# Macaron layer on eight cores: the second FFN's first mix and the last scores moved, and one row maximum for four heads

### What does this kernel compute?

```python
x = x + 0.5 * ffn(layernorm(x))
x = x + attn(layernorm(x))
x = x + 0.5 * ffn(layernorm(x))

def ffn(x):
    x_prev = shift_by_one_row(x)
    xr = mu_r * x + (1 - mu_r) * x_prev
    xk = mu_k * x + (1 - mu_k) * x_prev
    r = sigmoid(xr @ W_r.T)
    return r * (square(relu(xk @ W_k.T)) @ W_v.T)

def attn(x):            # 16 heads of 64, RoPE on q and k
    q, k, v = split(x @ Wqkv + bqkv)
    scores = rope(q) @ rope(k).T / 8      # a window of 128 rows to each side
    return softmax(scores + mask) @ v @ Wo + bo
```

### What does the change do?

- The scores of the last two groups (n = 66 and 67) move from slots 78 and 79 to slots 80 and 81; their weighted sums, and the transposition of the last attention tile, move with them, and the units of slots 80 and 81 rotate over three banks.
- The transposing loads and the mix of the second FFN's first pair are a slot earlier (difference, scaling, sum for the keys at slots 67, 68 and 69); its second half (`scale_r`, `add_r`) and parts of the second pair's mix move by one slot.
- One row-maximum instruction covers the four heads of a group; each exponential waits for it.
- In the last stage the squares go from VectorE to ScalarE, each behind its ReLU.

```diff
 def group(p, s):
-    n = 8 * p + s - 12
+    i = 8 * p + s
+    n = i - 12 if i < 78 else (i - 14 if i >= 80 else -1)
     return (n // 4 + 1, n % 4) if 0 <= n < 68 else None
...
-                rotate(key, every if 8 * p + s < 12 else (three if p < 10 else seven))
+                rotate(key, every if 8 * p + s < 12 else (three if 8 * p + s < 82 else seven))
...
-                if s == 3 and 1 <= 2 * p - 3 <= 17:
+                if s == (3 if p < 10 else 5) and 1 <= 2 * p - 3 <= 17:
                     attn_t(2 * p - 3)
...
-                if (p, s) in ((8, 2), (8, 3)):
-                    tr("c", s)
+                if (p, s) == (8, 2):
+                    tr("c", 2)
+                    tr("c", 3)
...
-                a.wait_ge(S["rowmax"], 2 * n + j // 2 + 1)
+                a.wait_ge(S["rowmax"], n + 1)
                 a.activation(P[n % 2][:, 384 * j:384 * (j + 1)], pb[j][:, 0:384], AF.Exp,
                              bias=nmx[:, i:i + 1]).then_inc(S[f"ev{j}"], 1)
...
         for p in range(3, LAST + 1):
-            relu("c", p, 0)
-            relu("c", p, 1)
+            for u in range(2):
+                relu("c", p, u)
+                square("c", p, u)
             if p < LAST:
                 apply("c", 2 * p + 2)
                 apply("c", 2 * p + 3)
-            relu("c", p, 2)
-            relu("c", p, 3)
+            for u in range(2, 4):
+                relu("c", p, u)
+                square("c", p, u)
...
         def maxima(r, g):
             n = 4 * (r - 1) + g
-            for b in range(2):
-                for j in (2 * b, 2 * b + 1):
-                    v.wait_ge(*full(("S", r, g, j)))
-                v.tensor_reduce(nmx[:, 4 * (n % 2) + 2 * b:4 * (n % 2) + 2 * b + 2],
-                                AP(psum, 1024 * b, [[4096, 128], [512, 2], [1, 384]]), AX.X, ALU.max,
-                                negate=True).then_inc(S["rowmax"], 1)
+            for j in range(4):
+                v.wait_ge(*full(("S", r, g, j)))
+            v.tensor_reduce(nmx[:, 4 * (n % 2):4 * (n % 2) + 4], AP(psum, 0, [[4096, 128], [512, 4], [1, 384]]), AX.X,
+                            ALU.max, negate=True).then_inc(S["rowmax"], 1)
...
+                if (p, s) == (8, 3):
+                    mix_d("c", 1)
                 if (p, s) == (8, 4):
-                    mix_d("c", 1)
+                    scale_k("c", 1)
                 if (p, s) == (8, 5):
-                    scale_k("c", 1)
-                if (p, s) == (8, 6):
                     add_k("c", 1)
-                if (p, s) == (8, 7):
+                if (p, s) == (9, 0):
                     scale_r("c", 1)
-                if (p, s) == (9, 0):
+                if (p, s) == (9, 1):
                     add_r("c", 1)
-                if (p, s) == (9, 1):
+                if (p, s) == (9, 2):
                     mix_d("c", 2)
...
                 if (p, s) == (9, 7):
                     gate("c", 1, 1, 1)
+                    scale_r("c", 2)
                 if (p, s) == (10, 0):
-                    scale_r("c", 2)
-                if (p, s) == (10, 1):
                     add_r("c", 2)
...
-            for u in range(4):
-                square("c", p, u)
             if p < LAST:
                 mix_d("c", p + 1)
```

### What did one profiled run look like?

The page is one execution under the profiler, slowest core; times in us unless marked ns, Lnnn a source line. Parts: engine busy times, 40 slices in busy tenths (PEclk is TensorE's granted clock), DMA queues, the critical chain, the costliest instruction groups (busy, mean ns, idle before and its releaser), DMA issues.

```text
span 781.5 us, 17773 instructions; the slowest of 8 cores (769.6 to 781.5 us)
## 1 busy us (share of the span) xinstructions
PE 703.9 (90%) x5586; PEld 424.0 (54%) x5586; DVE 572.0 (73%) x1162; ACT 376.2 (48%) x691; POOL 299.3 (38%) x360
## 2 busy tenths in 40 slices
PE   1779989999999988989998989999796899999997
PEld 0654455655557665556555556655442545556553
DVE  3672978999735477879887977888986574778774
ACT  3435164455435665576767666656452313322231
POOL 3410142123211395787887887596400001111010
PEclk9989999999999999999999999999897999999999
DMA  9997189998783167997978797989697627323422
GB/s 180 200 171 110 56 251 214 198 230 196 164 159 86 37 104 139 137 191 163 194 159 194 159 181 158 168 148 195 162 212 129 195 46 216 108 97 120 128 53 90
DMA packets 206569, 119.13 MB, mean 152 GB/s; under 512 B 174224, under 2 KB 189072, under 8 KB 206480
## 3 DMA queue, kind: packets, MB, share of 16 engines
q1 hardware_dynamic: 190464, 103.07, 57.7%
q0 software_dynamic: 16016, 14.94, 14.5%
HBM read 57.40 MB, written 32.77 MB: 115 GB/s over the span
## 4 chain that ended last, share of the span: by engine, by line
PE 47%; DVE 21%; issue 11%; DMA 10%; ACT 4%; POOL 3%; SPq 2%; DVEq 1%; ACTq 0%; POOLq 0%
PE psum L1201 11%; PE psum L1155 7%; PE psum L1167 7%; PE psum L1214 6%; PE psum L1179 6%; DVE psum L901 3%; PE psum L1193 3%; DVE nmx L1008 3%; PE psum L1245 3%; PE psum L1262 3%; ACT P L699 2%; DMA wk<-wk 2%; DMA PT<-P 2%; DMA lnfc<-ltc 2%; DVE xkc L860 2%
## 5 line engine op out<-in xcount | busy, mean ns | idle before, releaser
L699 ACT ACTIVATE P<-psum,nmx 128x384 bf16<-128x384 f32 x272 | 136.2, 584 | 125.2 <-DVE nmx L1008 115.7
L271 POOL TENSOR_SCALAR mv<-mv 128x1 f32<-128x1 f32 x53 | 14.6, 275 | 351.0 <-DVE mv L805 247.6
L1008 DVE TENSOR_REDUCE nmx<-psum 128x2 f32<-128x768 f32 x136 | 123.4, 948 | 23.2 <-PE psum L1245 22.9
L331 POOL TENSOR_TENSOR rt<-raw,cosr 128x512 f16<-128x512 f16 x60 | 74.7, 1245 | 67.0 <-ACT raw L672 60.0
L1017 DVE TENSOR_TENSOR P<-P,masks 128x1024 bf16<-128x1024 bf16 x68 | 66.9, 984 | 29.9 <-ACT P L699 29.3
L1155 PE MATMUL psum<-xka,wk 128*128 128x256 f16 x576 | 68.9, 282 | 15.1 <-DVE xka L867 12.0
L334 POOL TENSOR_TENSOR rt<-raw,sinr 128x512 f16<-128x512 f16 x60 | 75.8, 1264 | 0.0
L1155 PEld LDWEIGHTS psum<-xka,wk 128*128 128x128 f16 x576 | 58.0, 101 | 25.8 <-issue 16.0
L1179 PE MATMUL psum<-wv,kfa 128*128 128x512 f16 x288 | 65.0, 386 | 4.4 <-ACT kfa L647 4.4
L672 ACT ACTIVATE raw<-psum,qkb_sb 128x256 f16<-128x256 f32 (+1 forms) x144 | 58.5, 484 | 21.2 <-PE psum L1201 20.9
L1214 PE MATMUL psum<-wo,atfm 128*128 128x512 f16 x272 | 67.7, 394 | 0.0
(11 more groups left out here) (98 smaller groups left out, 1011.5 us busy)
## 6 DMA issues: line engine op xcount, KB each, us to landing
xa<-x SPq DMA_DIRECT2D x18, 512.0 KB, 9.4
x<-xa SPq DMA_DIRECT2D x17, 512.0 KB, 3.9
xp<-x SPq DMA_DIRECT2D x17, 512.0 KB, 4.4
x<-xp SPq DMA_DIRECT2D x17, 512.0 KB, 3.6
xc<-x SPq DMA_DIRECT2D x16, 512.0 KB, 4.4
out<-xc SPq DMA_DIRECT2D x15, 512.0 KB, 2.6
ln<-l2t SPq DMA_DIRECT2D x18, 256.0 KB, 5.2
wk<-wk POOLq DMA_DIRECT2D x4, 512.0 KB, 19.3
```

The costliest lines, as they stand in the source:

```text
L331: g.tensor_tensor(AP(rt[0], ofs, tok(1)), AP(src, ofs, tok(1)), AP(cosr, 256 * tab + ofs, [[512, 128], [0, 2], [1, 128 * n]]), ALU.mult)
L699: a.activation(P[n % 2][:, 384 * j:384 * (j + 1)], pb[j][:, 0:384], AF.Exp, bias=nmx[:, i:i + 1]).then_inc(S[f"ev{j}"], 1)
L1008: v.tensor_reduce(nmx[:, 4 * (n % 2) + 2 * b:4 * (n % 2) + 2 * b + 2], AP(psum, 1024 * b, [[4096, 128], [512, 2], [1, 384]]), AX.X, ALU.ma ...
```

### How long did it take before?

| | before |
|---|---|
| time, median of 2 runs | 791.01 us (782.36 and 799.67) |
| time of the profiled execution | 783.13 us |
| its span, slowest core | 781.5 us (cores from 769.6) |
| granted TensorE clock of the cores | 0.973 to 0.980 |
| busy: TensorE, VectorE, ScalarE, GpSimd | 90%, 73%, 48%, 38% |
| TensorE busy, 262 to 545 us (attention) | 266.2 of 283 us, clock 0.98 |
| TensorE busy, 545 to 620 us (end of attention) | 58.3 of 75 us, clock 0.86 |
| TensorE busy, 655 to 781 us (second FFN) | 114.4 of 126 us, clock 1.00 |

### What did the forecast say?

The prediction took TensorE as busy nearly all the time in attention, with 0.64 us of slack before scores wait for exponentials. It summed 782.5 + 20 - 13 + 1 to about 790 us, range 770 to 806 us.

### What happened to the run time?

Slower: a run takes 3.2% more time than it did.

The changed kernel takes 808.66 us (median of 11 executions) against 784.48 us (median of 10 of the kernel before on the same chip). The ratio is 1.032, with a 95% interval of 1.029 to 1.034: the change costs some 24 us.

What follows compares the result with a forecast made beforehand.

Steps and rivals of the forecast that it cites:

- later exponentials: Attention slots: with one maximum over four heads the first exponential starts some 0.8 us later; 20 us lost in all.
- the end of attention: Last attention slots: first mix's scaling about 5 us, sooner gates about 5 us, matmuls at lower clock about 3 us; 13 us won.
- the squares: Last stage: squares come about 0.8 us later on ScalarE than on VectorE, mostly hidden by the next pairs; 1 us lost.
- The loss per slot: Attention slots: the 0.64 us of slack is gone; 0.35 us lost in each of some 57 slots.
- the size of the chain from one group's scores to the next: Attention slot, scores to scores: 0.67 + 1.85 + 2.00 + 0.1, about 4.6 us, where the slot had 4.36 us.
- GpSimd's stretching of VectorE's work: Attention slots: where GpSimd stretches VectorE's work the loss is larger; no separate size given, within the 0.35 us a slot.
- the strongest way to be wrong: Attention: VectorE's other work already fills the wait for exponentials, the long maximum costs nothing: 769 us; no separate chance given.
- The win at the first mix: End of attention: scaling of 6.16 us, done a slot earlier, meets less RoPE on GpSimd; about 5 us won.
- The win at the two slots without scores: End of attention: gates come sooner, against waits of 3.94 and 2.89 us, about 5 us; about 3 us more from lower-clock matmuls.

### Why was the prediction right or wrong?

The prediction was 790 us: 782.5 us, plus 20 us for later exponentials, less 13 us for the end of attention, plus 1 us for the squares. The measured 808.66 us lies past its range. The direction of every large term but one was right; the sum failed because the loss was taken too small and a win was counted that is not there.

The times of single runs that follow are mean spans of single cores, which lie 5 to 8 us under the time of the slowest core; the kernel before has 776.9 or 776.6 us by them.

The main cause of the outcome is the row maximum over four heads. It makes every exponential of a group wait for all four heads: they start 1.85 us after the maximum begins, where the first two heads' could start after 1.05 us. With this alone in the kernel before, the cores took 804.2 us in place of 776.9 us, 27.3 us more. With the two old maxima kept and only the wait drawn out to the end of the second, they took 803.9 us, 27.0 us more. With the two maxima put back into the changed kernel they took 776.9 us, as before the change. So it is the wait, not the length of the instruction and not the moved work.

**The loss per slot was mis-sized: 0.35 us forecast, 0.44 us measured (24.9 us over the first 56 slots, where the prediction took 20 us for 57).** The mechanism was named rightly, 0.8 us of delay against 0.64 us of slack, but the step that failed is the size of the chain from one group's scores to the next, put at 0.67 + 1.85 + 2.00 + 0.1, about 4.6 us, against 4.36 us of a slot before. Even in the 22 of 56 slots where nothing stretches it, it takes 4.77 to 4.80 us: the maximum starts 0.79 us after the scores, no longer 0.67 us, since it must now wait for four heads and not for two, and the next scores start 0.14 us behind the exponentials. For GpSimd's stretching of VectorE's work the prediction added about 0.1 us, taken from no row; it did not follow VectorE's part of the round. Before each maximum VectorE must mask the group before, and the mask waits for the same exponentials. In the plain slots the mask (0.67 to 0.81 us) is done just before the scores are. Where it is stretched beside GpSimd (1.17 to 1.54 us) the maximum waits for VectorE, and a slot is 5.15 us or more; where the sum of an output projection stands before the maximum too, 5.75 to 5.88 us. The 15 slots of the one kind and the 12 of the other lost 19 of the 24.9 us. On average a slot took 4.88 us before and 5.33 us after. The plain chain with the exponentials 0.8 us earlier is some 3.9 us, under the 4.36 us that TensorE's own work takes, which is why such slots of the kernel before did not show it as a wait.

**VectorE's other work did not hide it.** That was the strongest way to be wrong that the prediction gave. Such work does sit in the gap (sums and statistics behind the maximum), but in most slots only the normalisation, about 1 us, is there to fill 2 us. TensorE's busy time between 300 and 540 us fell from 229.5 to 212.2 us.

**The win at the first mix was right.** About 5 us were forecast. With the mixes' move alone the stretch around it fell from 16.7 to 12.0 us and the cores ended 3.9 us earlier. In the kernel before five of the eight scalings took 1.15 to 1.19 us and three 0.27 to 0.28 us (6.16 us in all); each of the five started 0.05 to 0.08 us behind the start of an instruction of GpSimd's RoPE, which takes 1.15 us, and ended just behind it. In the changed kernel, ahead of the RoPE, each took 0.28 us (1.65 us in all, as they overlap). The Trainium skill, "SBUF — State Buffer", section "Who interferes with whom", says that VectorE and GpSimd share a pair of ports under an exclusive lock, which a `tensor_scalar` of VectorE may need; the trace's 1.15 to 1.19 us against 0.28 us agrees.

**The win at the two slots without scores was the wrong step: 8 us forecast (5 of waits, 3 of clock), and a loss measured.** With that move alone the cores took 779.7 us against 776.6 us, 3.2 us more. The prediction took it that VectorE, freed of two groups' scores there, would come to its gates sooner, and that waits of 3.94 us (for a gate) and 2.89 us (for exponentials) would go. Without scores in those slots TensorE still waits 2.63 and 3.29 us for VectorE's gates of the second FFN, whose results must leave the three rotating banks; and the two last groups, put among the next keys, bring their wait for the exponentials with them (2.32 us, before an output projection that takes over one of their banks). From the last maximum ahead of those slots to the matmuls with W_v of the first pair in the last stage TensorE's waits add up to 13.6 us with this move and 11.0 us before (means over eight cores), which is most of the 3.2 us. Nor did TensorE keep its clock: with this move alone the granted clock was 0.87 from 580 to 620 us on one core (core 2), and 0.83 to 0.91 on the eight cores of the kernel before; in the changed kernel the drop lies later, 0.88 from 620 to 660 us. It moved, it did not go. Of the waits, 0.86 us is for an output projection's sum that now comes later, at the matmuls with W_k of that first pair. Why the waits fall out this way was read from the traces, not tried.

**The squares** were put at 1 us. Put back on VectorE in the changed kernel, they gave about 2 us, hardly beyond the measurement's interval, 1.4 us of it in the first two pairs of the last stage; the term was small and stays so.

Together the moves won 3.9 us and lost 3.2 us and the little of the squares: 0.0 ± 1.9 us with all of them and the two old maxima, where 12 us were counted. That is some 12 us of the miss, and the undersized wait some 7 us (27.3 us where 20 us were counted).

### What carries over to other kernels?

Before two short instructions are merged into one, ask who waits for the first of them. Here the merge spared VectorE 0.07 us in a group and made ScalarE start 0.8 us later in each, 27 us in all. The Trainium skill, "Perfetto Trace Analysis", section "Optimizing Scalar/DVE Operations", gives both sides: larger instructions where the engine is saturated, and breaking them up where it is not but makes another engine wait; VectorE was busy 194 of 240 us in the attention stage, and the runs agree with the second. A slack read from one slot is not the slack of the loop: follow the chain once round to the same instruction, across all engines, and compare its length with the bottleneck's own work. And when the cause of a wait is moved, look for what stands next behind it.

### What did the runs show of the hardware?

A maximum of 128x1536 f32 from four PSUM banks took 1.751 us, two of 128x768 took 0.948 us each and 1.82 us as a pair: the merged form saves less than 0.1 us. The eight scalings of 128x256 f16 took 6.16 us in all beside GpSimd's element-wise work and 1.65 us without it. The mask of 128x1024 bf16 took 0.68 to 0.69 us whenever GpSimd was idle and 0.67 to 1.65 us beside it.
